# Two transformer layers on one core: four shared PSUM banks, masked maxima in layer two, and new places for the side work

## What was changed

1. In both attentions the two rings of two PSUM banks become one ring of four, `misc`, for side items and maxima in their common order; the lists are padded to a multiple of four (`even`).
2. In layer two (`latent`) the causal mask of the maxima is added as in layer one: one 512-column matmul for a bank of several heads, and for a bank of one head in the reduction on VectorE.
3. In layer two the row of maxima is kept as two bf16 rows, high and low, moved by two DMAs, and subtracted with a bf16 matmul of 2 rows instead of one of 128 float32 rows.
4. `PLACES` gives the side work of the feed forwards a tile and one of seven slots in the tile; the feed forwards keep their ring of two.
5. Most numbers in `SLOTS` are new.

```diff
+PLACES = {
+    True: {
+        "center": (0, 1),
+        "norm": (1, 1),
+        "xT": (2, 6),
+        "routerT": (3, 4),
+        "logits": (4, 2),
...
+        def beside(t, slot):
+            for name, place in PLACES[moe].items():
...
         for t in tiles:
-            if begin_at is not None:
-                begin(t - begin_at)
...
+            beside(t, 0)
             if t >= 2:
                 add("low", t - 2)
+            beside(t, 1)
...
 SLOTS = {
     (False, 0): {
-        "row0": [17.5],
-        "row1": [19.5],
-        "row2": [4],
-        "row3": [9.5],
-        "sums": [0, 2, 3, 5, 5.5, 6, 7.5, 9.5, 11, 11],
-        "y_first": [15.5, 15.5, 15.5],
+        "row0": [16],
+        "row1": [19],
+        "row2": [3.5],
+        "row3": [9],
+        "sums": [0, 2, 3, 5.5, 5.5, 6.5, 8, 9, 11, 11.5],
+        "y_first": [16.5, 16.5, 16.5],
         "oproj": [14.5, 14.5],
-        "query": [5.5, 6, 6.5, 7],
-        "queryT": [10.5, 10.5, 12, 13],
+        "query": [5.5, 5.5, 5.5, 8],
+        "queryT": [10.5, 12, 12.5, 12.5],
         "tops0": [15, 15],
-        "tops1": [15.5, 17.5, 19, 19],
-        "tops2": [0, 1, 1.5, 2, 2.5, 2.5, 3, 3],
-        "tops3": [3, 5.5, 6, 6, 6.5, 7.5, 7.5, 9],
+        "tops1": [16.5, 16.5, 18, 19],
+        "tops2": [0.5, 0.5, 1.5, 2, 2, 2.5, 2.5, 3],
+        "tops3": [3, 4.5, 5, 5.5, 6, 7, 7.5, 8],
...
-        return [lambda h=h: add("top", p, q, tuple(range(h, h + per)), ring="top")
+        return [lambda h=h: add("top", p, q, tuple(range(h, h + per)), ring="m")
...
-        if (count["m"] + (2 if latent else TT + 2)) % 2:
-            add("even", ring="m")
+        while count["m"] % 4:
+            add("even", count["m"] % 4, ring="m")
...
-        mrow = m.sb("mrow", [P, 2, HPAIR, P], F32R)
+        mrow = m.sb("mrow", [P, 2, HPAIR, P], BF16 if latent else F32R)
...
+        MROWS = 2 if latent else 1
...
-        misc = [m.ps(f"misc{i}", [P, 512]) for i in range(2)]
-        topb = [m.ps(f"top{i}", [P, 512]) for i in range(2)]
+        misc = [m.ps(f"misc{i}", [P, 512]) for i in range(4)]
...
-                        if not latent and len(heads) == 1:
+                        if len(heads) == 1:
 
                             dve.sem_inc(passed, 1)
-                            bank = topb[i % 2][:, 0:n]
+                            bank = misc[i % 4][:, 0:n]
                             nc.vector.tensor_tensor_reduce(bank, bank, w["mask_row"][:, 4 * P - n:4 * P], 1.0, MASKED,
                                                            ALU.add, ALU.max,
...
-                        nc.vector.tensor_copy(mrow[MT, q % 2, 0, :], misc[i % 2][0:HPAIR, 0:P]).then_inc(misc_free, 1)
+                        maxima, high_row, low_row = misc[i % 4][0:HPAIR, 0:P], mrow[MT, q % 2, 0, :], mrow[MT, q % 2, 1, :]
+                        if latent:
+                            nc.vector.tensor_copy(high_row, maxima).then_inc(rows_high, 1)
+                            dve.wait_ge(rows_high, item("topT", rows) + 1)
+                            nc.vector.tensor_tensor(low_row, maxima, high_row, ALU.subtract).then_inc(misc_free, 1)
...
                     if kind == "top":
                         p, q, heads = args
-                        pe.wait_ge(top_free, item("top", i) + 1)
+                        pe.wait_ge(misc_free, item("m", i) + 1)
...
-                        shared = not latent and len(heads) > 1
+                        shared = len(heads) > 1
                         if shared:
 
-                            nc.tensor.matmul(topb[i % 2][:], w["identb"][:],
+                            nc.tensor.matmul(misc[i % 4][:], w["identb"][:],
                                              at(w["mask_row"], 4 * P - n, (0, len(heads)), (1, n)), start=True, stop=False)
                         for c, h in enumerate(heads):
                             kh = keyh[:, 0 if latent else 2 * p + h // HG, 0:n]
-                            ins = nc.tensor.matmul(topb[i % 2][:, c * n:(c + 1) * n], qa[:, p % 2, h, q * P:(q + 1) * P],
-                                                   kh, start=not shared,
-                                                   stop=not latent and (not shared or h == heads[-1]))
-                            if latent:
-                                ins = nc.tensor.matmul(topb[i % 2][:, (c + 1) * n - P:(c + 1) * n], w["identb"][:],
-                                                       w["mask_row"][:], start=False, stop=True)
-                        ins.then_inc(top_ready, 1)
+                            ins = nc.tensor.matmul(misc[i % 4][:, c * n:(c + 1) * n], qa[:, p % 2, h, q * P:(q + 1) * P],
+                                                   kh, start=not shared, stop=not shared or h == heads[-1])
+                        ins.then_inc(misc_ready, 1)
...
-                                     (w["minus_one"][:], shift)]
+                                     (w["minus_one"][0:MROWS], shift[0:MROWS])]
```

More of the change, by code:

```diff
@@ L222 @@
 AHEAD = 5
+PLACES = {
[5 more added lines that the diff above has]
+        "logits": (4, 2),
+        "share": (5, 0),
+        "rank": (6, 1),
+        "even": (2, 2),
+        "combine": (8, 6),
+        "yT": (3, 0),
+        "y_center": (3, 2),
+        "residual": (4, 1),
+        "c_scale": (4, 1),
+        "c_oproj": (4, 6),
+        "c_yT": (9, 1),
+        "c_residual": (13, 1),
+    },
+    False: {
+        "center": (0, 1),
+        "norm": (1, 2),
+        "xT": (2, 0),
+        "yT": (2, 4),
+        "y_center": (3, 4),
+        "residual": (4, 1),
+        "c_scale": (2, 3),
+        "c_oproj": (4, 2),
+        "c_yT": (6, 4),
+        "c_residual": (7, 1),
+    },
+}
 def feed_forward_steps(nt, moe):
@@ L257, in add, with carried_out, opening, leaving @@
             items += ring
[L259 to L264, removed]
+        def carried_out(name):
+            if name == "c_oproj":
+                for k in range(KD):
+                    add("c_oproj", k, ring=True)
+            elif name == "c_yT":
+                for c in range(2):
+                    add("c_yT", c, ring=True)
+                add("c_center")
+            else:
+                add(name)
+        def opening(name):
+            if name == "xT":
                 for k in range(KD):
                     add("xT", k, ring=True)
[L267 to L274, removed]
+            elif name in ("routerT", "logits", "combine", "even"):
+                add(name, ring=True)
+            else:
+                add(name)
+        def leaving(name):
+            if name == "yT":
+                for c in range(2):
+                    add("yT", c, ring=True)
+            else:
+                add(name)
+        def beside(t, slot):
+            for name, place in PLACES[moe].items():
+                if name in ("yT", "y_center", "residual"):
+                    if end_at is not None and place == (t - end_at + 2, slot):
+                        leaving(name)
+                elif name.startswith("c_"):
+                    if first and place == (t, slot):
+                        carried_out(name)
+                elif begin_at is not None and place == (t - begin_at, slot):
+                    opening(name)
         def down(t):
@@ L281, in build @@
         if tiles[0] == 0:
-            begin(0)
+            opening("center")
             add("weights", 0)
-            begin(1)
+            opening("norm")
+            opening("xT")
             add("c_recip")
@@ L287, in build @@
                 add("router")
-                begin(2)
+                opening("routerT")
+                opening("logits")
                 add("project", 0)
                 add("weights", 1)
-                begin(3)
+                opening("share")
                 add("project", 1)
                 add("table")
-                begin(4)
+                opening("rank")
+                opening("combine")
             else:
@@ L318, in build @@
                 add("weights", t + 2)
-            if t == end_at:
-                for c in range(2):
-                    add("yT", c, ring=True)
+            beside(t, 2)
             if moe:
                 add("spread", t, ring=True)
+            beside(t, 3)
             add("product", t)
+            beside(t, 4)
             if t >= 1:
                 add("high", t - 1)
+            beside(t, 5)
             if t >= 2:
                 down(t - 2)
[L329 to L332, removed]
+            beside(t, 6)
         if tiles[-1] == nt - 1:
@@ L338, in build @@
             down(nt - 1)
[L339 to L342, removed]
+            leaving("yT")
+            leaving("y_center")
+            leaving("residual")
         counts[len(counts)] = items
@@ L864 @@
         "row3": [10],
-        "sums": [2.5, 4.5, 4.5, 8.5, 10.5, 11, 11, 14.5, 16.5, 17.5],
-        "y_rest": [10, 12],
+        "sums": [3.5, 4.5, 6.5, 6.5, 8.5, 8.5, 12.5, 12.5, 12.5, 14],
+        "y_rest": [11, 18.5],
         "oproj": [19, 19],
```

(89 more changed lines are left out.)

46 lines of the change are left out of this document (21 added, 25 removed).

## The computation

```python
x = x + layernorm(L0_attn(layernorm(x)))   # grouped-query attention with rotary part: 32 heads of 64, 8 key heads
x = x + layernorm(L0_ffn(layernorm(x)))    # 8 experts of width 176, top 2, and a shared expert of width 352
x = x + layernorm(L1_attn(layernorm(x)))   # latent attention: 16 heads, 128 + 64 rotary, latent width 64
x = x + layernorm(L1_ffn(layernorm(x)))    # silu(gate) * up, width 1024
# x: 4 sequences x 512 tokens x 256, float32; both attentions are causal softmax(q k^T * scale) v
```

## Where the time went without the edit

| what | value |
|---|---|
| median of 3 runs | 2185.35 us (2183.85 to 2188.71) |
| profiled execution, its own time | 2188.83 us |
| its span | 2187.0 us |
| TensorE (PE) busy | 1911.8 us, 87% |
| VectorE (DVE) busy | 1310.0 us, 60% |
| ScalarE (ACT) busy | 1113.0 us, 51% |
| GpSimd (POOL) busy | 908.3 us, 42% |
| mean granted clock of TensorE | 0.945 |

### One profiled run, no edit

The page is one execution under the profiler, slowest core; times in us unless marked ns, Lnnn a source line. Parts: engine busy times, 40 slices in busy tenths (PEclk is TensorE's granted clock), DMA queues, the critical chain, the costliest instruction groups (busy, mean ns, idle before and its releaser), DMA issues. The chain is left out here.

```text
span 2187.0 us, 28376 instructions
## 1 busy us (share of the span) xinstructions
PE 1911.8 (87%) x8231; PEld 1371.2 (63%) x8231; DVE 1310.0 (60%) x2918; ACT 1113.0 (51%) x2102; POOL 908.3 (42%) x756
## 2 busy tenths in 40 slices
PE   5789889888898888897798999789999899997997
PEld 3566566566565556564576777667676677674676
DVE  4566656766676656763666555556457457544664
ACT  2587656676576656666332222147455455464221
POOL 3476646666466646665000000235345355342010
PEclk8799999999999999999899999689999999998999
DMA  2001001010111101001300003000000000002000
GB/s 92 20 21 45 31 26 50 30 41 21 48 34 36 36 20 50 31 31 56 100 22 1 1 0 119 1 1 12 11 21 17 16 10 20 21 11 77 11 20 19
DMA packets 37242, 67.41 MB, mean 31 GB/s; under 512 B 13040, under 2 KB 15984, under 8 KB 36592
## 3 DMA queue, kind: packets, MB, share of 16 engines
q1 hardware_dynamic: 37104, 65.77, 9.5%
HBM read 62.46 MB, written 2.88 MB: 30 GB/s over the span
## 5 line engine op out<-in xcount | busy, mean ns | idle before, releaser
L1364 POOL TENSOR_TENSOR a_probs_l<-a_probs,a_probs_h 128x512 fp32r<-128x512 f32 x320 | 425.4, 1334 | 332.8 <-ACT a_probs L1435 164.9
L1364 POOL TENSOR_TENSOR lent_high<-a_probs,lent_high 128x512 fp32r<-128x512 f32 x160 | 207.9, 1299 | 284.6 <-ACT a_probs L1435 180.1
L1433 ACT ACTIVATE a_probs_h<-a_score 128x512 fp32r<-128x512 f32 x320 | 191.8, 599 | 237.0 <-PE a_score L1799 232.2
L1435 ACT ACTIVATE a_probs<-a_score 128x512 f32<-128x512 f32 x480 | 285.6, 595 | 19.2 <-POOL lent_high L1364 16.0
L1602 DVE TENSOR_REDUCE a_mcol<-a_top 128x2 f32<-128x512 f32 (+3 forms) x272 | 172.0, 655 | 103.9 <-PE a_top L1768 63.3
L519 ACT ACTIVATE f_sg<-f_gate 128x512 f32<-128x512 f32 x88 | 52.7, 598 | 303.5 <-PE f_gate L700 303.5
L1764 PE MATMUL a_top<-a_keyh,a_qa 128*128 128x512 f32 (+3 forms) x512 | 167.8, 405 | 34.5 <-DVE a_mcol L1597 33.8
L1359 POOL TENSOR_TENSOR a_rot<-a_rot,a_crossed 128x512 f32<-128x512 f32 (+2 forms) x160 | 157.0, 987 | 84.6 <-DVE a_crossed L1553 84.1
L1597 DVE CUSTOM_DVE_ANT_0 a_top<-a_top,layer_mask_row 128x384 f32<-128x384 f32 (+1 forms) x256 | 158.0, 640 | 46.8 <-PE a_top L1764 41.7
L1444 ACT ACTIVATE a_drow<-a_pv 1x512 f32<-1x512 f32 x192 | 113.1, 589 | 123.8 <-PE a_pv L1812 119.5
L111 POOL TENSOR_TENSOR f_out_rstd<-f_out_var,all_minus_half 128x4 f32<-128x4 f32 x10 | 13.0, 1304 | 380.3 <-DVE f_out_var L106 380.3
(11 more groups left out here) (245 smaller groups left out, 4737.5 us busy)
## 6 DMA issues: line engine op xcount, KB each, us to landing
a_rtile<-a_recips SPq DMA_DIRECT2D x120, 128.0 KB, 2.9
f_stage<-in_f_weights SPq DMA_DIRECT2D x22, 384.0 KB, 3.3
a_wq_raw<-in_a_query SPq DMA_DIRECT2D x16, 512.0 KB, 3.5
t_wo<-in_a_out SPq DMA_DIRECT2D x16, 512.0 KB, 3.5
t_wo<-a_recips SPq DMA_DIRECT2D x56, 128.0 KB, 2.9
a_rowsums<-a_drow SPq DMA_DIRECT2D x192, 2.0 KB
t_out<-a_recips SPq DMA_DIRECT2D x4, 512.0 KB, 5.9
t_out<-in_a_wo SPq DMA_DIRECT2D x1, 2048.0 KB, 7.9
```

The lines of the kernel that those rows point to most:

```text
L1364: nc.gpsimd.tensor_tensor(probs_l[:, i % 2, :], probs[:, i % WHOLE, :], probs_h[:, i % 3, :].bitcast(F32), ALU.subtract).then_inc(lows_rea ...
L1433: nc.scalar.activation(probs_h[:, i % 3, :], score[i % 2][:], ACT.Exp, scale=scale)
L1435: nc.scalar.activation(probs[:, i % WHOLE, :], score[i % 2][:], ACT.Exp, scale=scale).then_inc(probs_ready, 1)
```

## Expected

The prediction took TensorE, busy 1912 of 2187 us, to bound the kernel where the change acts. It summed 15 + 4 + 26 + 3 = 48 us saved, so 2138 us, range 2105 to 2168.

## On the chip

The kernel now needs 5.5% less time.

The changed kernel takes 2067.58 us (median of 4 runs, 2061.46 to 2072.33) beside 2187.03 us for the kernel before (2183.85 to 2189.18): a ratio of 0.9453, 95% interval 0.9418 to 0.9489. It is 119.5 us faster, where 48 us were forecast and 2105 us was the lower end of the range.

A forecast was written before the change was run, and what follows sets the result against it.

The forecast's parts named there:

- 15 + 4 us for layer two's masks: Layer two's maxima: 15 us from dropping masks of 128 single-head blocks, about 4 us from 48 wide masks replacing 128 small.
- 26 us for waits in the attentions: TensorE's waits for maxima banks, last transposed queries and transpose banks: 35 us removed, less a quarter for single order.
- 3 us for the feed forwards: New places of the feed forwards' side work, put at 3 us saved.
- nothing for the bf16 row: Layer two's shift matmul: keeps its 512 columns when its row becomes bf16, so no time was counted.
- three waits (33.8, 20.1 and 19.5 us): TensorE's waits for a maxima block's bank, the last transposed queries, and a bank before the next transposes.
- a quarter for one order: Share of the 35 us lost to single order in one ring, whose items of rotation are slow to leave.
- its 73 us: Sum of TensorE's three attention waits, of which half, put at 35 us, was taken as removable.
- off the path: Layer two: VectorE's masked reduction and extra copy of each maxima row cost nothing, VectorE being busy under two thirds.
- two of their slices: The page's slices of layer two's attention, where TensorE was said to be busy nine tenths and more.
- The rival of the prediction: Attentions' one ring delays maxima behind rotated queries, feed forwards' places bunch VectorE's work: 2195 us; chance 0.08 for slower.

## Afterwards

### Why the prediction was wrong

The prediction summed 15 + 4 us for layer two's masks, 26 us for waits in the attentions and 3 us for the feed forwards, counted nothing for the bf16 row, and came to 48 us. The direction was right and the size wrong by more than half: 119.5 us were measured, because two terms were far too small.

The main cause of the measured outcome is time that TensorE no longer waits: its idle time fell from 275.2 to 188.1 us, which is 87 of the 126 us between the two profiled spans. Two parts of the change brought it: the new places of the feed forwards' side work, tried by themselves, and in the attentions the ring of four banks with its new places, each half tried by itself. The other 39 us are busy time, with 200 fewer matmuls and a granted clock of 0.965 instead of 0.945.

**The feed forwards' places, put at 3 us, are worth 50.8 us.** With them alone the kernel took 2137.05 us instead of 2187.81. The step that failed is this term, put at 3 us without a row of the trace: the waits there were never added up. TensorE's waits in the first feed forward before were short and many (total us, times, longest):

```profile
PE f_misc L735 <- DVE f_cmb L602: 8.6, 3, 3.1
PE f_y L784 <- DVE f_hl L617: 8.2, 8, 2.7
PE f_misc L712 <- DVE f_xn L118: 3.7, 3, 2.0
PE f_misc L730 <- DVE f_lt L580: 3.3, 4, 0.9
```

The router's chain stood back to back, each transpose on TensorE right behind the VectorE step that feeds it: `combine` behind `rank`, `logits` behind `routerT`, the transposes of x behind the norm. In the new places other matmuls stand between. The two longest waits at the down projection (`f_y`, 2.5 and 2.7 us) are another case: VectorE did the next sequence's norm statistics ahead of the low part that TensorE waited for. In the same stretch of the changed kernel what is left is this:

```profile
PE f_y L826 <- DVE f_hl L659: 1.7, 2, 1.0
PE f_misc L816 <- DVE f_cT L651: 1.6, 1, 1.6
```

TensorE's idle time in that feed forward falls from 28.6 us (316.1 - 287.5) to 5.4 (277.6 - 272.25), which is 23 us. The stretch became 38.5 us shorter: the other 15 us are busy time, for the same 1186 matmuls, and the granted clock of the stretch rose from 0.95 to 0.99 of full speed between its levels of 1.2 and 2.4 GHz. By these clocks 0.05 of 316.1 us and 0.01 of 277.6 us were lost, so the clock makes some 13 of the 15 us, an estimate. This was the second fault of the method: a removed wait was priced at its own length or less, while here each microsecond of wait cost 1.7 (38.5 / 23.2). The price is not fixed: with the ring of four alone, the same feed forward with the same side work and 30.8 us of idle time had a clock of 0.98 and took 310.0 us, from where the new places would have saved 1.3 us for each microsecond (32.4 / 25.4). The Trainium skill, "TensorE: Matmul & The Clock Gate", section "HAM oscillation — how this bites in real kernels", describes that waits between bursts of matmuls bring the clock down to half, and the trace agrees in direction: 0.95 and 0.98 in two kernels with the waits, 0.99 without.

**The ring and the new places of the attentions, put at 26 us, are worth about 79 us as a pair, the ring alone 38, and the places alone cost 40.** The pair was not run without the rest of the change: the 79 us are the remainder of the 119.5 us after the parts tried by themselves: 119.5 - 50.8 (feed forwards) - 12.5 (masks) + 22.8 (the row's cost). In layer one's score blocks, where of all parts only these two act, the lengths can be read directly: 946.4 us before, 942.0 with the ring alone, 969.6 with the places alone, 891.5 with both. Untouched, that stretch came to 949.3 and 945.9 us in two other kernels, so about 3 us are noise. Here neither half does it alone. In layer two the ring alone took its blocks from 547.8 to 532.4 us, and nothing on record shows a further gain there from the new places. The prediction took half of three waits (33.8, 20.1 and 19.5 us) as the ring's gain and less a quarter for one order. With the ring alone the wait for maxima banks did go, but 22.9 us of waiting for the move of the row of maxima (5.9 before) and 16.8 us for ScalarE took its place; idle time fell by 10.1 us in all, and busy time, at a granted clock of 0.95 for 0.97, rose by 5.6. With the places alone, which set many maxima closer and earlier, two banks were too few: the wait for maxima banks rose to 41.1 us, and the whole kernel was 40 us slower, 2226.53 us. The step that failed is treating the new places as neutral. In layer one they were the half without which the ring mostly moves the wait to the next dependence. With both, idle time in these blocks fell from 120.9 to 80.4 us and busy time from 825.5 to 811.1, where the prediction counted 26 us for both attentions. (Half of its 73 us is 36.7 and not 35; that changes little.)

**The masks, put at 19 us, are worth 12.5 us.** Merged masks alone took the kernel from 2186.54 to 2174.06 us. TensorE's busy time in layer two's blocks fell by 17.3 us, close to the sum, but some of it may be the granted clock (0.99 instead of 0.98, by which 5 to 6 us, an estimate), and 5.8 us came back as idle time. The prediction had put VectorE's masked reduction off the path. VectorE's busy time there rose from 318.7 to 325.8 us, and TensorE's waits for other work of VectorE grew with it, for the norm from 3.2 to 4.7 us and for the squares of the latent part from 0.9 to 2.3; that the reduction is the cause was not tried by itself. The mechanism was right, and the size was put half as large again as measured. That TensorE binds these blocks holds, busy 518.8 of 547.8 us, though two of their slices read eight tenths and not nine.

**The bf16 row, counted as nothing, costs about 23 us.** The prediction reasoned that the matmul which subtracts the maxima keeps its 512 columns when its row becomes bf16. The type indeed cost nothing, but the number of rows did: the changed kernel lets 2 rows multiply where 128 had. With the bf16 rows kept and all 128 rows used, the kernel took 2044.79 us instead of 2067.58, and with the float32 row of before 2044.91 us. This explains why layer two's score blocks gained nothing (547.8 to 548.6 us): masks, ring and places took 23.5 us off (524.3 us with the float32 row), and the 2-row matmul put 24.3 back. This error went the other way and hid a part of the two small terms: without it the kernel was 142 us faster than before.

The rival of the prediction, that one ring makes quick maxima wait behind slow queries and costs more than it brings, did not come true for the change as a whole. The wait for queries ahead of the maxima was 23.6 us with the ring alone, against 17.2 before in the same stretch, and 5.7 us with the ring and the new places. That new places can bring new waits was right where the ring was left out.

### What to carry to other kernels

Add up TensorE's idle time of each stage (length less busy time), not only the longest single waits: short waits of 1 to 3 us made a term of 51 us here that had been put at 3, and each microsecond of them took up to 1.7 us off. More buffers and a new order of the work are one change: buffers without places brought 38 us, but only 4 in layer one's score blocks, where TensorE met the next dependence; places without buffers were 40 us slower; both together brought about 79. A side product of a change, such as a matmul cut to the rows that it needs, deserves a look at the distance from start to start around it, because its neighbours may pay.

### What the hardware showed that was not expected

A matmul of 2 rows between matmuls of 128 rows loses time on both sides. In layer two of the changed kernel it started 0.33 us after the matmul before, and the next one 0.31 us after it, where 0.23 is usual (1719.95 to 1720.18 us just ahead of it). In one unit followed from the matmul ahead, four steps took 1.21 us, and 0.92 with all 128 rows. Over the 160 units TensorE's busy time in layer two's score blocks was 30.4 us more with 2 rows than with 128 (530.7 against 500.3), 0.19 us for each; 8.7 us of that came off its idle time (26.6 to 17.9), so the blocks were 21.7 us longer (548.6 against 526.9), 0.14 for each. A matmul of 65 rows in layer one of the kernel before, between others of 128, shows nothing of it, with 0.22 us to its start and 0.25 to the next:

```profile
79.02 0.39 PE L1799 MATMUL a_score<-a_qa,a_keyh 128*128 128x512 f32 x1
79.24 0.40 PE L1799 MATMUL a_score<-a_mrow,a_keyl 65*128 65x512 f32 x1
79.49 0.39 PE L1799 MATMUL a_score<-all_mask_k,all_identb 128*128 128x512 bf16 x1
```

The Trainium skill, "TensorE: Matmul & The Clock Gate", section "Step-by-step: what each phase is for", says that weight loads are pulled ahead of running matmuls if their row groups do not conflict or the background buffer is the target, and that the row count does not matter for a load's time. The time of the load itself agrees (0.09 us for 2 rows, 0.10 for 128 in bf16). The pull-ahead does not tell the two cases apart: the load of the bf16 weights is recorded at the start of its own matmul with 2 rows (1720.51 and 1720.51) and with 128 (1710.65 and 1710.66), and only the first loses time. Why few rows cost it, and from how many rows on it stops, stays open.

The second surprise is how much the granted clock can fall with short waits, and how little the share of idle time alone tells of it. In the first feed forward before, the clock fell to 0.50 at 1116.5 us, right behind a wait of 3.1 us that ended at 1116.1, and again at 1195.0, behind one of 2.7. Layer two's beginning, with 21.3 us of idle time in 74.7, ran at a clock of 0.69, the first feed forward at 0.95 with 9% of idle time and at 0.99 with 2%. But layer one's score blocks had 0.97 with 13% of idle time before and 0.95 with 12% with the ring alone, and the first feed forward had 0.98 with 10% in that kernel.
